# 125-row transfers laid as 112 rows and 13, and transfers with 128 outermost, in every stage of a graph and expert network

## The chip, the core and the metric

The kernel runs on one core of a Trainium2 chip. The metric is the device time of one execution in microseconds, as the median of several runs. TensorE multiplies matrices; VectorE (DVE), ScalarE (ACT) and GpSimd (POOL) work on tiles of up to 128 partitions; SyncE (SP) issues transfers. Transfers between the main memory (HBM) and the tiles in SBUF are issued by instructions of SyncE, ScalarE or GpSimd, wait in a queue of the issuer, and are carried out by 16 DMA engines. A transfer adds to a semaphore when it has landed; other engines wait for a count of it.

## What is computed

12500 nodes with 256 numbers each pass through four blocks, each on a layer norm of x, all in float32:

```python
x = x + L0_gnn(layernorm(x), W_self, W_neigh, src, dst)
x = x + L0_ffn(layernorm(x), ...)         # 8 experts, all of them for each node
x = x + L1_gnn(layernorm(x), edge_weight, W_rel, b_rel, W_root, gamma, beta, src, dst)
x = x + L1_ffn(layernorm(x), ...)         # routed, the best expert of 8, capacity 1.25

def L0_gnn(feat):                         # 212500 edges, sorted by dst
    h_self, h_neigh = feat @ W_self, feat @ W_neigh
    h_sparse = keep_32_largest_of_each_row(h_neigh)
    return h_self + segment_sum(h_sparse[src], dst) / max(degree, 1)

def L0_ffn(x):
    w = softmax(mean(x) @ Wr + br)
    h = relu(bn(x @ W1[e] + b1[e])); h = relu(bn(h @ W2[e] + b2[e]))
    return sum_e(w[e] * (h @ Wo[e] + bo[e]))

def L1_gnn(x):
    agg = segment_sum(x[src] * edge_weight, dst)
    out = agg @ W_rel.T + b_rel + x @ W_root.T
    out = relu(batchnorm_over_nodes(out))
    return relu(out + x)

def L1_ffn(h):                            # an expert: relu(h @ w1 + b1) @ w2 + b2
    probs = softmax(h @ gate_w + gate_b); e = argmax(probs)
    return probs[e] * expert[e](h) where the node has a slot, else 0
```

## The kernel before

The nodes are taken in 25 groups (`G`) of 500 (`GRP`), a group as `PER` = 4 subtiles of `SUB` = 125 rows, one row to a partition. The edges are taken in 208 blocks of 1024. The stages follow one another; each is a block of its own, at whose end the engines meet, and its results pass through tables in HBM.

**First stage** (`first_linear`, 0 to 468 us). For each group: load x (L326), layer norm (VectorE, and ScalarE for the root, `a_dev`, L400), transposes and a product with [W_self | W_neigh] on TensorE into four PSUM banks `hp`. ScalarE copies them to `a_h`: the left half, added to x by VectorE, is the table `xs` ("x plus self"). VectorE takes the 32 largest of the right half in four rounds of eight (MAX8 L526, then `a_left`, L533), GpSimd turns what is left into `a_mask` (L467) and multiplies it with the right half into `a_kept` (L471), which is stored as the table `kept`. VectorE writes `a_left` only when GpSimd has read it. On the side the stage loads one raw 256x256 matrix of an expert in each group and splits it into two parts (the dense stage uses them), zeroes the table `sum0`, and plans in two steps, of 152 and 298 us on, which blocks of edges touch which window of nodes (L549 to L577 on VectorE, two reductions over the partitions on GpSimd, L482 and L486).

What SyncE issues in each group g, in this order: the load of x for g+2 (`load_x`, L326), the raw matrix (`load_raw`, L332), the store of x plus self of g-1 (`store_xs`, L338), the second half of the kept rows of g-2 (`store_kept`, L344), zeros for a group's sums (`zero_sums`, L320), the first half of the kept rows of g-1. `a_kept` is one buffer of four subtiles; `kept_out[0]` and `kept_out[1]` tell when its halves have been stored, and GpSimd waits for them before it writes (L471). x has a ring of three, `a_h` of two.

All loads and stores of 125-row tiles but those of the routing stage and of `sum0` are laid "(j p) d -> p j d": partition p holds rows p, 125+p, 250+p, 375+p of the group, and a transfer has runs of 1 KB. Matrices and column tables are laid "(k p) n -> p k n", one transfer for both halves k, with 128 outermost.

**Dense stage** (`dense_layer`, 468 to 3253). GpSimd gathers the kept rows of each edge from HBM, 128 rows a gather (L697, 1664 of them, in a ring two blocks deep); TensorE adds them up by one-hot matrices (L730) and the window is added to `sum0`. Once a group's sums are complete, SyncE loads them and `xs` (L916, L917; `load`), VectorE adds (L1172 on), and TensorE runs the eight experts on the group's columns (L966, L1002). The results x2 and its layer norm `x_normed` are stored (`store_normed`, L921 and L923) and `sum1` is zeroed for the next stage (L926).

**Second sum** (`second_sum`, 3253 to 5387). 1664 gathers of x_normed rows (L1414), the weighted sums by TensorE (L1441), each window read from `sum1`, added to and written back by SyncE. When a group is complete, ScalarE's queue loads its sums (L1480) and x_normed (L1481), TensorE turns them into columns (L1451) and multiplies with W_rel and W_root, and ScalarE's queue stores the output columns (L1493) as the table `oT`.

**Routing** (`column_stats` and `route`, 5387 to 5657). A batch norm over the nodes, gates and expert slots. `route` loads its row tables in pairs already: `PARTS = ((0, 112), (112, SUB))`, laid "(p j) d -> p j d", so that partition p holds rows 4p to 4p+3 and a run is 4 KB. Its load of `oT` (L1736) is one transfer of both halves; `back()` (L1790) transposes every fourth column of `rT` to get such rows.

**Experts** (`experts`, 5657 to 6272). The rows of each expert are loaded in tiles of 256 slots (L2083), as "(s p) w -> p s w", and go through w1 and w2 on TensorE.

What follows are the functions that the change touches, first_linear's among them.

Of the kernel before, what the change touches and what calls it, by code (L numbers as in the profile page):

```python
# [28 lines left out]
D = 256  # L29
# [3 lines left out]
GRP = SUB * PER  # L33
CH = 8
# [164 lines left out]
def first_linear(nc, A, M, T, S, P, sem, W):  # L199
    G, NB = P.groups, P.blocks  # L200
    with ExitStack() as life:
# [15 lines left out]
        h = sb("a_h", [SUB, 2, PER, 2 * D])  # L217
# [3 lines left out]
        kept = sb("a_kept", [SUB, PER, D])  # L221
# [22 lines left out]
        x_first = [sem(f"a_x_first{j}") for j in range(PER)]  # L244
# [17 lines left out]
        kept_out = [sem(f"a_kept_out{n}") for n in range(PER // 2)]  # L262
# [41 lines left out]
        with nc.Block() as block:  # L304

            @block.sync
            def _(sp):
                for j in range(PER):
                    sp.dma_start(x[:, 0, j, :], A["x"][j * SUB:(j + 1) * SUB, :]).then_inc(x_first[j], 16)
                sp.dma_start(w[:, :, :], A["w_first"].rearrange("(k p) n -> p k n", p=128)).then_inc(consts_in, 16)  # L310
                sp.dma_start(x[:, 1, :, :], rows_of(A["x"], 1)).then_inc(x_in, 16)
                sp.dma_start(dst_i[:, :], A["dst"]).then_inc(edges_in, 16)
                sp.dma_start(T["src"][:, :], A["src"]).then_inc(edges_in, 16)
                sp.wait_ge(x_in, 16)
                sp.dma_start(x[:, 2, :, :], rows_of(A["x"], 2)).then_inc(x_in, 16)
                sp.wait_ge(set_up, 4)

                def zero_sums(g):
                    rows = M["sum0"][bass.ds(g * GRP, GRP) if not isinstance(g, int) else slice(g * GRP, g * GRP + GRP), :]
                    sp.dma_start(rows.rearrange("(p j) c -> p (j c)", j=PER), zeros[0:SUB, 0:PER * (D + 1)]).then_inc(zeroed, 16)  # L320

                def load_x(g):

                    apart(sp, x_in, (g - 1) * 16, S["started"])
                    apart(sp, hp_done, (g - (XRING - 1)) * PER, S["started"])
                    sp.dma_start(half(x, g), rows_of(A["x"], g)).then_inc(x_in, 16)  # L326

                def load_raw(g, m):

                    apart(sp, raw_in, (g - 1) * 16, S["started"])  # L330
                    apart(sp, rest_done, g, S["started"])
                    sp.dma_start(half(raw, g), A[f"L0_ffn_{names[m]}"][bass.ds(expert_of(g, m), 1), :, :].rearrange("e (k p) n -> p (e k) n", p=128)).then_inc(raw_in, 16)  # L332

                def store_xs(g):

                    apart(sp, h_done, g * PER + 2 * PER, S["started"])
                    apart(sp, xs_out, g * 16, S["started"])
                    sp.dma_start(rows_of(M["xs"], g), half(h, g)[:, :, 0:D]).then_inc(xs_out, 16)  # L338
# [21 lines left out]
                for m, (start, end) in enumerate(((2, E0), (E0, 2 * E0), (2 * E0, G - 2))):  # L360
                    with sp.Fori(start, end) as g:
# [7 lines left out]
                store_kept(G - 2, 1)  # L369
                store_kept(G - 1, 0)  # L370
                store_kept(G - 1, 1)
                sp.wait_ge(xs_out, 16 * G)
                for n in range(PER // 2):
# [1988 lines left out]
```

## Time and profile before

| | us |
|---|---|
| median of 3 runs | 6285.6 (6284.05 to 6285.78) |
| the profiled execution | 6273.21 |
| its span | 6271.7 |
| TensorE busy | 4968.6 (79%) |
| GpSimd busy | 4123.2 (66%) |
| VectorE busy | 3150.0 (50%) |
| ScalarE busy | 2062.2 (33%) |
| moved by DMA | 806.57 MB, mean 129 GB/s |

The shares are means over stages with different limits; the stages have to be read one by one. A table of stretches gives each engine's busy time and the share of time that the 16 DMA engines worked, beside the rate. A timeline gives each instruction's start and length, and in brackets the idle time before it with what ended it. For a queue (SPq, ACTq) the length of an issue is the time that the issuing engine spent on it, not that of the transfer.

### The profile page before, as it was taken

Reading aid. Unit: us, or ns where it says so; the run is one execution under the profiler, and the core shown is the slowest. Engines: PE = TensorE matmul, PEld = TensorE weight load, DVE = VectorE, ACT = ScalarE, POOL = GpSimd, SP = SyncE. Lnnn points to the kernel's source line nnn. Section 1 sums busy time; section 2 is a strip of 40 time slices with the busy share of each in tenths; the row PEclk is TensorE's granted clock in tenths of the full one; section 3 lists DMA queues with packets and bytes.
Section 4 is the critical chain, followed back from the end, with each engine's and each line's share of the span. In section 5 each row is a group of like instructions: output and inputs, shape, how many; then the busy total and the mean of one; then the engine's idle time right before and its main releaser. Section 6 shows DMA issues by size and latency. Waiting matters only on the chain. (4 is left out here: it accounts for less than half of the span.)

```text
span 6271.7 us, 110264 instructions
## 1 busy us (share of the span) xinstructions
PE 4968.6 (79%) x24380; PEld 4063.6 (65%) x24381; DVE 3150.0 (50%) x8505; ACT 2062.2 (33%) x3728; POOL 4123.2 (66%) x4306
## 2 busy tenths in 40 slices
PE   7664999999999999999966666666666666668998
PEld 3333788888888888888854444444444444557998
DVE  7772556565656565656543333333333333456666
ACT  3320445454545554445430000000000000445665
POOL 3446777777777777776517777777777777164554
PEclk8776999999999999999987877888888888658999
DMA  3333444444444444444424555555555555783211
GB/s 135 127 122 93 112 120 117 121 117 120 117 119 118 121 112 124 113 122 112 104 86 137 157 157 150 157 152 157 157 157 158 154 156 155 203 230 110 70 57 38
DMA packets 464767, 806.57 MB, mean 129 GB/s; under 512 B 83980, under 2 KB 333649, under 8 KB 464585
## 3 DMA queue, kind: packets, MB, share of 16 engines
q0 software_dynamic: 212096, 505.03, 31.4%
q1 hardware_dynamic: 215831, 244.40, 12.3%
q10 hardware_dynamic: 36658, 55.44, 2.5%
q14 instruction: 156, 1.28, 0.1%
q8 instruction: 26, 0.43, 0.0%
HBM read 606.84 MB, written 199.97 MB: 129 GB/s over the span
## 5 line engine op out<-in xcount | busy, mean ns | idle before, releaser
L697 POOL DMA_INDIRECT b_rows<-kept_rows,b_index x1664 | 1714.3, 1030 | 705.8 <-issue 441.6
L1414 POOL DMA_INDIRECT c_rows<-x_normed,c_index x1664 | 1579.9, 949 | 648.4 <-issue 476.7
L1441 PE MATMUL c_sum_ps<-c_rows,c_sel 128*128 128x256 f32 x3328 | 1092.1, 493 | 795.4 <-DMA c_rows<-x_normed,c_index 507.4
L1441 PEld LDWEIGHTS c_sum_ps<-c_rows,c_sel 128*128 128x128 f32 x3328 | 800.9, 249 | 1092.8 <-issue 487.6
L1105 ACT ACTIVATE b_h_part<-b_h_ps,b_shift,b_g 128x500 fp32r<-128x500 f32 x800 | 613.3, 767 | 901.5 <-PE b_h_ps L970 900.0
L730 PE MATMUL b_sum_ps<-b_rows,b_sel 128*128 x3328 | 791.2, 390 | 102.0 <-DVE b_sel L776 53.5
L730 PEld LDWEIGHTS b_sum_ps<-b_rows,b_sel 128*128 128x128 f32 x3328 | 638.2, 194 | 223.9 <-issue 127.4
L1245 DVE TENSOR_TENSOR b_h_part<-b_h_full,b_h_part 128x500 fp32r<-128x500 f32 x800 | 532.3, 679 | 490.7 <-ACT b_h_full L1105 372.2
L1002 PE MATMUL b_y_ps<-first_of_Wo,b_h_part 128*128 128x256 f32 x3200 | 655.9, 298 | 61.8 <-DVE b_h_part L1245 58.4
L1485 ACT ACTIVATE c_sums_columns<-c_t_ps 128x500 f32<-128x500 f32 x50 | 27.0, 585 | 1895.4 <-PE c_t_ps L1451 1864.8
L1516 DVE TENSOR_TENSOR c_win<-c_sum_ps,c_so_far 128x256 f32<-128x256 f32 x208 | 88.3, 424 | 1074.2 <-PE c_sum_ps L1441 783.7
L1105 ACT ACTIVATE b_h_full<-b_h_ps,b_shift,b_g 128x500 f32<-128x500 f32 x800 | 612.7, 766 | 0.0
L1002 PEld LDWEIGHTS b_y_ps<-first_of_Wo,b_h_part 128*128 128x128 f32 x3200 | 520.7, 194 | 76.8 <-issue 57.3
L1237 DVE SCALAR_TENSOR_TENSOR b_acc<-b_y_ps,b_gate,b_acc 125x256 f32 (+1 forms) x800 | 347.1, 478 | 386.4 <-PE b_y_ps L1002 386.4
L1526 DVE TENSOR_SCALAR c_sel<-c_at_base,dst_of_edge,c_weight 128x128 f32<-128x128 f32 x1664 | 448.1, 358 | 41.0 <-DVE c_at_base L1521 39.0
L1002 PE MATMUL b_y_ps<-rest_of_Wo,b_h_part 128*128 128x256 f32 x1600 | 458.9, 287 | 0.0
L776 DVE TENSOR_TENSOR b_sel<-b_at_base,dst_of_edge 128x512 f32<-128x512 f32 x416 | 272.2, 692 | 156.6 <-PE b_sum_ps L730 108.5
L966 PE MATMUL b_h_ps<-b_x_part,first_of_W 128*128 128x500 f32 x800 | 314.9, 394 | 7.6 <-issue 6.3
L966 PE MATMUL b_h_ps<-b_h_part,first_of_W 128*128 128x500 f32 x800 | 315.3, 394 | 0.1
L1002 PEld LDWEIGHTS b_y_ps<-rest_of_Wo,b_h_part 128*128 128x128 f32 x1600 | 311.5, 195 | 4.7
L966 PE MATMUL b_h_ps<-b_h_part,rest_of_W 128*128 128x500 f32 x800 | 311.2, 389 | 0.0
L966 PE MATMUL b_h_ps<-b_x_part,rest_of_W 128*128 128x500 f32 x800 | 311.1, 389 | 0.0
(252 smaller groups left out, 7549.4 us busy)
## 6 DMA issues: line engine op xcount, KB each, us to landing
sum<-b_win POOLq DMA_DIRECT2D x208, 128.5 KB
b_rows<-kept_rows,b_index POOLq DMA_INDIRECT x1664
c_rows<-x_normed,c_index POOLq DMA_INDIRECT x1664, 2.9
c_so_far<-sum SPq DMA_DIRECT2D x208, 128.0 KB, 2.3
sum<-c_win SPq DMA_DIRECT2D x208, 128.0 KB
expert_rows<-c_zeros ACTq DMA_DIRECT2D x32, 520.0 KB, 4.5
f_w<-in_L_ffn_w POOLq DMA_DIRECT2D x16, 1024.0 KB, 8.0
f_rows<-expert_rows SPq DMA_DIRECT2D x49, 260.0 KB
```

What stands on the lines that cost most here:

```text
L697: nc.gpsimd.indirect_dma_start(out=rows[:, r % 2, j, 0:D], out_offset=None, in_=table, in_offset=bass.IndirectOffsetOnAxis(ap=index[:, r, ...
L730: nc.tensor.matmul(bank, sel[:, j, :], block[:, j, :], start=j == 0, stop=j == CH - 1).then_inc(rows_used, 1)
L776: nc.vector.tensor_tensor(sel[:, h * half:(h + 1) * half, :], at_base[:, :].unsqueeze(1).to_broadcast([128, half, WIN]), column_of(T["dst" ...
L966: nc.tensor.matmul(banks[m][:, 0:GRP], w[:, e, k, m * 128:(m + 1) * 128], parts[0][:, k, :], start=k == 0 and w is weight[0], stop=False)
L1002: last = nc.tensor.matmul(to, h2[h][:, k, j * SUB:j * SUB + 128], wo[w][:, e, k, :], start=k == 0 and n == 0, stop=k == KD - 1 and n == 2)
L1105: nc.scalar.activation(to[:, m, 0:GRP], ps[m][:, 0:GRP], ACT.Relu, bias=shift[name][:, e, m:m + 1], scale=cols[name]["g"][:, e, m:m + 1]). ...
L1237: nc.vector.scalar_tensor_tensor(out=slot_of(acc, g, j), in0=part, scalar=gate[:, j, e:e + 1], in1=slot_of(acc, g, j), op0=ALU.mult, op1=A ...
L1245: nc.vector.tensor_tensor(rest[:, m, 0:GRP], h_full[layer][:, m, :], first[:, m, 0:GRP], ALU.subtract).then_inc(rest_done, 1)
L1414: nc.gpsimd.indirect_dma_start(out=rows[:, r, j, :], out_offset=None, in_=M["xl"], in_offset=bass.IndirectOffsetOnAxis(ap=index[:, r, j:j ...
L1441: nc.tensor.matmul(sum_ps[:, r % 2, 0:D], sel[:, r % 2, j, :], rows[:, r, j, :], start=j == 0, stop=j == CH - 1).then_inc(rows_used, 1)
L1516: nc.vector.tensor_tensor(win[:, :], bank, so_far[:, :], ALU.add).then_inc(win_out, 1)
L1526: last = nc.vector.tensor_scalar(sel[:, r % 2, j, :], at_base[:, :], column_of(T["dst"], b * CH + j), column_of(weight, b * CH + j), ALU.i ...
```

## The change

`PARTS` and `LANDED` (32, what a pair adds to a semaphore) move to the top of the file and are used in all stages.

- Every load and store of a 125-row tile in the first, the dense and the second stage becomes two transfers, of rows 0 to 111 and 112 to 124, laid as "(p j) d", with runs of 4 KB. Which row of a group stands on which partition changes with it, everywhere alike. Counts in waits go from 16 to 32 a group.
- `a_h` is laid so that its left half of a group is one run; `a_kept` is doubled. A group's kept rows are stored whole, one group later than the first half was (g-2 in group g), with one semaphore `kept_out` instead of two; GpSimd waits for the store of two groups back.
- In the first stage's group the zeros go ahead of the store of x plus self. The first group of x is loaded by two transfers in place of four.
- The raw matrices, the stores and loads of the table `oT` become two transfers each, one for each k, with 128 rows outside.
- `back()` reads contiguous columns, since the rows are laid "(p j)" from the second sum on. The experts' rows are loaded as "(p s) w", one run for the two slots of a partition.

The core of the diff:

```diff
-        h = sb("a_h", [SUB, 2, PER, 2 * D])
+        h = sb("a_h", [SUB, 2, 2, PER, D])
-        kept = sb("a_kept", [SUB, PER, D])
+        kept = sb("a_kept", [SUB, 2, PER, D])
...
-        def rows_of(dram, g, first=0, count=PER):
+        def rows_of(dram, g):
-            at = g * GRP + first * SUB
-            return dram[slice(at, at + count * SUB) if isinstance(g, int) else bass.ds(at, count * SUB), :].rearrange("(j p) d -> p j d", p=SUB)
+            at = g * GRP
+            return dram[slice(at, at + GRP) if isinstance(g, int) else bass.ds(at, GRP), :].rearrange("(p j) d -> p (j d)", j=PER)
...
-                for j in range(PER):
-                    sp.dma_start(x[:, 0, j, :], A["x"][j * SUB:(j + 1) * SUB, :]).then_inc(x_first[j], 16)
+                for low, high in PARTS:
+                    sp.dma_start(whole(x[:, 0, :, :], low, high), rows_of(A["x"], 0)[low:high]).then_inc(x_first, 16)
...
-                    sp.dma_start(half(raw, g), A[f"L0_ffn_{names[m]}"][bass.ds(expert_of(g, m), 1), :, :].rearrange("e (k p) n -> p (e k) n", p=128)).then_inc(raw_in, 16)
+                    of_expert = A[f"L0_ffn_{names[m]}"][bass.ds(expert_of(g, m), 1), :, :].rearrange("e r n -> (e r) n")
+                    for k in range(KD):
+                        sp.dma_start(half(raw, g)[:, k, :], of_expert[k * 128:(k + 1) * 128, :]).then_inc(raw_in, 16)
...
-                def store_kept(g, n):
-
-                    apart(sp, kept_out[n], g * 16, S["started"])
-                    apart(sp, kept_done, g * PER + (2 * n + 2), S["started"])
-                    sp.dma_start(rows_of(M["kept"], g, 2 * n, 2), kept[:, 2 * n:2 * n + 2, :]).then_inc(kept_out[n], 16)
+                def store_kept(g):
+
+                    apart(sp, kept_out, g * LANDED, S["started"])
+                    apart(sp, kept_done, g * PER + PER, S["started"])
+                    for low, high in PARTS:
+                        sp.dma_start(rows_of(M["kept"], g)[low:high], whole(of_group(kept, g), low, high)).then_inc(kept_out, 16)
...
-                    store_xs(g - 1)
-                    if not isinstance(g, int) or g > 1:
-                        store_kept(g - 2, 1)
-                    zero_sums(g)
-                    store_kept(g - 1, 0)
+                    zero_sums(g)
+                    store_xs(g - 1)
+                    if not isinstance(g, int) or g >= 2:
+                        store_kept(g - 2)
...
-                    apart(pool, kept_out[j // 2], g * 16, S["started"])
-                    nc.gpsimd.tensor_tensor(kept[:, j, :], mask[:, :], slot_of(h, g, j)[:, D:2 * D], ALU.mult).then_inc(kept_done, 1)
+                    if not isinstance(g, int) or g > 1:
+                        apart(pool, kept_out, (g - 1) * LANDED, S["started"])
+                    nc.gpsimd.tensor_tensor(slot_of(kept, g, j), mask[:, :], of_group(h, g)[:, 1, j, :], ALU.mult).then_inc(kept_done, 1)
...
-                    sp.dma_start(sums[:, :, :], group_rows(M["sum0"], g)).then_inc(sums_in, 16)
-                    sp.dma_start(xs[:, :, :], group_rows(M["xs"], g)).then_inc(sums_in, 16)
+                    for low, high in PARTS:
+                        sp.dma_start(sums[low:high, :, :], group_rows(M["sum0"], g)[low:high]).then_inc(sums_in, 16)
+                    for low, high in PARTS:
+                        sp.dma_start(xs[low:high, :, :], group_rows(M["xs"], g)[low:high]).then_inc(sums_in, 16)
...
-                    act.dma_start(o[:, :, :], M["sum1"][bass.ds(g * GRP, GRP), :].rearrange("(j p) d -> p j d", p=SUB)).then_inc(o_in, 16)
-                    act.dma_start(xl[:, :, :], M["xl"][bass.ds(g * GRP, GRP), :].rearrange("(j p) d -> p j d", p=SUB)).then_inc(o_in, 16)
+                    for to, table in ((o, "sum1"), (xl, "xl")):
+                        for low, high in PARTS:
+                            act.dma_start(to[low:high, :, :], M[table][bass.ds(g * GRP, GRP), :].rearrange("(p j) d -> p j d", j=PER)[low:high]).then_inc(o_in, 16)
...
-                    act.dma_start(M["oT"][:, bass.ds(g * GRP, GRP)].rearrange("(k p) n -> p k n", p=128), half(oT, g)).then_inc(oT_out, 16)
+                    for k in range(KD):
+                        act.dma_start(M["oT"][k * 128:(k + 1) * 128, bass.ds(g * GRP, GRP)], half(oT, g)[:, k, :]).then_inc(oT_out, 16)
...
-                            last = nc.tensor.transpose(u[:, j, k * 128:(k + 1) * 128], rT[:, k, :].rearrange("p (n j) -> p j n", j=PER)[:, j, :], T["ident"][:, :])
+                            last = nc.tensor.transpose(u[:, j, k * 128:(k + 1) * 128], rT[:, k, j * SUB:(j + 1) * SUB], T["ident"][:, :])
...
-                    sp.dma_start(half(rows, q), M["buf"][bass.ds(first_slot, TOK), :].rearrange("(s p) w -> p s w", p=128)).then_inc(rows_in, 16)
+                    sp.dma_start(half(rows, q), M["buf"][bass.ds(first_slot, TOK), :].rearrange("(p s) w -> p s w", p=128)).then_inc(rows_in, 16)
```

What moves on the queues is seen best in the order of instructions. SyncE's queue in the first stage, in the loop over the groups of the matrix Wo, from the store of x plus self to the end of the group, before (ISA and REGISTER_ALU are waits and address arithmetic):

```order
L338 DMA x_plus_self<-a_h 125x4x256
L87 ISA x2
L344 ISA
L344 DMA kept_rows<-a_kept 125x2x256
L320 ISA
L320 DMA sum<-a_zeros 125x1028
L87 REGISTER_ALU
L344 DMA kept_rows<-a_kept 125x2x256
```

The same place now, from the last transfer of zeros on:

```order
L335 DMA sum<-a_zeros 13x1028
L89 REGISTER_ALU x2
L357 ISA
L357 REGISTER_ALU
L357 DMA x_plus_self<-a_h 112x1024
L357 ISA
L357 DMA x_plus_self<-a_h 13x1024
L89 ISA x2
L364 ISA
L364 REGISTER_ALU
L364 DMA kept_rows<-a_kept 112x1024
L364 ISA
```

The zeros now stand ahead of x plus self, the two stores of half a group have become one pair (its 13 rows follow the last line), and a group has ten transfers in place of six.

ScalarE's queue in the second sum, where the rows of a complete group are loaded, before:

```order
L87 ISA
L1480 ISA
L1480 DMA c_group_sums<-sum 125x4x256
L1481 DMA c_group_normed<-x_normed 125x4x256
L1484 REGISTER_ALU
L1485 ACTIVATE c_sums_columns<-c_t_ps 128x500
```

and now:

```order
L89 ISA
L1507 ISA
L1507 DMA c_group_sums<-sum 112x1024
L1507 ISA
L1507 DMA c_group_sums<-sum 13x1024
L1507 DMA c_group_normed<-x_normed 112x1024
L1507 DMA c_group_normed<-x_normed 13x1024
L1510 REGISTER_ALU
L1511 ACTIVATE c_sums_columns<-c_t_ps 128x500
```

Four issues stand ahead of the first copy of columns in place of two. The order of the computing instructions is the same on all engines.

## Rows read from the trace of the kernel before

**Rows 1.** The table of stretches: us, busy of PE, PEld, DVE, ACT, POOL, clock, DMA share, GB/s.

```profile
320.00:469.00 149.00, 88.86 (x225) 44.32 (x224) 106.29 (x448) 44.54 (x99) 61.06 (x76) 0.75 0.35 122
469.00:611.00 142.00, 56.80 (x154) 39.95 (x155) 25.81 (x67) 6.41 (x16) 95.39 (x97) 0.64 0.41 98
611.00:3120.00 2509.00, 2424.13 (x13105) 2107.70 (x13104) 1469.89 (x3327) 1241.77 (x1948) 1831.72 (x1775) 0.99 0.47 117
3260.00:5341.00 2081.00, 1289.37 (x4049) 910.50 (x4049) 670.69 (x2328) 77.93 (x138) 1575.68 (x1660) 0.82 0.52 156
5392.00:5570.00 178.00, 145.59 (x676) 138.65 (x676) 114.23 (x329) 112.11 (x202) 60.00 (x50) 0.52 1.05 291
```

**Rows 2.** The costliest groups: line, engine, operation; busy, mean ns; idle before, its releaser.

```profile
L1414 POOL DMA_INDIRECT c_rows<-x_normed,c_index x1664 | 1579.9, 949 | 648.4 <-issue 476.7
```

**Rows 3.** Timeline of SyncE's queue, one group of the first stage: start, length, instruction.

```profile
215.28 1.10 SPq L326 DMA_DIRECT2D a_x<-in_x  x1
216.91 6.79 SPq L332 DMA_DIRECT2D a_raw<-in_L_ffn_W  x1
...
225.10 3.52 SPq L344 DMA_DIRECT2D kept_rows<-a_kept  x1
...
233.02 0.90 SPq L326 DMA_DIRECT2D a_x<-in_x  x1
```

**Rows 4.** Waits of the first stage: us in all, how many, the longest.

```profile
POOL a_kept L471 <- DMA kept_rows<-a_kept: 169.9, 38, 7.4
...
DVE a_left L533 <- POOL a_mask L467: 50.2, 16, 8.2
```

**Rows 5.** Timeline of ScalarE, five of the 25 a_dev, one to a group.

```profile
24.69 0.29 ACT L400 ACTIVATE a_dev<-a_mean_var,a_eps 125x4 f32<-125x4 f32 x1
...
134.97 0.30 ACT L400 ACTIVATE a_dev<-a_mean_var,a_eps 125x4 f32<-125x4 f32 x1 [0.52 <-DVE a_mean_var L508]
...
298.09 0.30 ACT L400 ACTIVATE a_dev<-a_mean_var,a_eps 125x4 f32<-125x4 f32 x1 [0.57 <-DVE a_mean_var L508]
320.79 0.29 ACT L400 ACTIVATE a_dev<-a_mean_var,a_eps 125x4 f32<-125x4 f32 x1
...
422.81 0.29 ACT L400 ACTIVATE a_dev<-a_mean_var,a_eps 125x4 f32<-125x4 f32 x1
```

**Rows 6.** Timeline of VectorE around the first step of the planning.

```profile
152.85 0.27 DVE L549 TENSOR_SCALAR base_of_block<-a_over_partitions 128x208 f32<-128x208 f32 x1
...
154.83 0.43 DVE L526 MAX8 a_top<-a_hp 125x8 f32<-125x256 f32 x1 [0.30 <-DVE a_blocks_diagonal L553]
...
180.98 0.09 DVE L533 MATCH_VALUE_LOAD a_left<-a_top,a_hp 125x8 f32 x1 [8.23 <-POOL a_mask L467]
```

**Rows 7.** Timeline of SyncE's queue and GpSimd at the end of the first stage.

```profile
443.84 17.19 SPq L344 DMA_DIRECT2D kept_rows<-a_kept  x3
...
458.07 0.72 POOL L471 TENSOR_TENSOR a_kept<-a_mask,a_h 125x256 f32<-125x256 f32 x1 [7.42 <-DMA kept_rows<-a_kept]
...
467.61 0.37 SPq L903 DMA_DIRECT2D b_b<-in_b_columns  x1
```

**Rows 8.** DMA issues by size: transfer, queue, count, KB each, us from issue to landing.

```profile
expert_rows<-c_zeros ACTq DMA_DIRECT2D x32, 520.0 KB, 4.5
```

**Rows 9.** Timeline of the dense stage's start: the last early load, VectorE's first sum.

```profile
588.75 0.31 SPq L916 DMA_DIRECT2D b_sums<-sum  x1
...
601.30 0.17 DVE L1172 TENSOR_SCALAR b_deg<-b_sums 125x4 f32<-125x4 f32 x1 [37.26 <-DMA b_xs<-x_plus_self]
```

**Rows 10.** Timeline of SyncE's queue at the end of the dense stage.

```profile
3240.66 0.26 SPq L923 DMA_DIRECT2D x_normed<-b_xl  x1
...
3253.04 0.38 SPq L1378 DMA_DIRECT2D c_weight<-in_edge_weight  x1
```

**Rows 11.** Timeline of ScalarE's queue and TensorE, the last group of the second sum.

```profile
5360.46 0.54 ACTq L1480 DMA_DIRECT2D c_group_sums<-sum  x1
...
5371.62 1.92 PE L1451 MATMUL c_t_ps<-identity,c_group_sums 125*128 125x125 f32 x8 [14.93 <-DMA c_group_normed<-x_normed]
```

More of the change, by code:

```diff
@@ L33 @@
 GRP = SUB * PER
+PARTS = ((0, 112), (112, SUB))
+LANDED = 16 * len(PARTS)
 CH = 8
@@ L242, in first_linear @@
         hp = [pb(f"a_hp{j}", [128, 512]) for j in range(PER)]
-        x_first = [sem(f"a_x_first{j}") for j in range(PER)]
+        x_first = sem("a_x_first")
         x_in = sem("a_x_in")
@@ L261, in first_linear @@
         kept_done = sem("a_kept_done")
-        kept_out = [sem(f"a_kept_out{n}") for n in range(PER // 2)]
+        kept_out = sem("a_kept_out")
         xs_out = sem("a_xs_out")
@@ L318, in zero_sums @@
                 def zero_sums(g):
-                    rows = M["sum0"][bass.ds(g * GRP, GRP) if not isinstance(g, int) else slice(g * GRP, g * GRP + GRP), :]
-                    sp.dma_start(rows.rearrange("(p j) c -> p (j c)", j=PER), zeros[0:SUB, 0:PER * (D + 1)]).then_inc(zeroed, 16)
+                    for low, high in PARTS:
+                        sp.dma_start(rows_of(M["sum0"], g)[low:high], zeros[low:high, 0:PER * (D + 1)]).then_inc(zeroed, 16)
                 def load_x(g):
-                    apart(sp, x_in, (g - 1) * 16, S["started"])
+                    apart(sp, x_in, (g - 1) * LANDED, S["started"])
@@ L325, in load_x @@
                     apart(sp, hp_done, (g - (XRING - 1)) * PER, S["started"])
-                    sp.dma_start(half(x, g), rows_of(A["x"], g)).then_inc(x_in, 16)
+                    for low, high in PARTS:
+                        sp.dma_start(whole(half(x, g), low, high), rows_of(A["x"], g)[low:high]).then_inc(x_in, 16)
                 def load_raw(g, m):
-                    apart(sp, raw_in, (g - 1) * 16, S["started"])
+                    apart(sp, raw_in, (g - 1) * (16 * KD), S["started"])
@@ new lines, in store_xs @@
+                    for low, high in PARTS:
+                        sp.dma_start(rows_of(M["xs"], g)[low:high], whole(of_group(h, g)[:, 0, :, :], low, high)).then_inc(xs_out, 16)
+                def store_kept(g):
+                    apart(sp, kept_out, g * LANDED, S["started"])
+                    apart(sp, kept_done, g * PER + PER, S["started"])
+                    for low, high in PARTS:
+                        sp.dma_start(rows_of(M["kept"], g)[low:high], whole(of_group(kept, g), low, high)).then_inc(kept_out, 16)
@@ L360, in _ @@
                 for m, (start, end) in enumerate(((2, E0), (E0, 2 * E0), (2 * E0, G - 2))):
+                    if start < 2:
+                        group(start, m)
+                        start += 1
                     with sp.Fori(start, end) as g:
@@ L368, in _ @@
                 store_xs(G - 1)
[L369 to L373, printed above, removed]
-                    sp.wait_ge(kept_out[n], 16 * G)
-                sp.wait_ge(zeroed, 16 * (G + 2))
+                for g in range(G - 2, G):
+                    store_kept(g)
+                sp.wait_ge(xs_out, LANDED * G)
+                sp.wait_ge(kept_out, LANDED * G)
+                sp.wait_ge(zeroed, LANDED * G + 32)
             @block.scalar
@@ L488, in _ @@
                 groups_of(pool, 2, lambda g: group(g, 2))
-                for n in range(PER // 2):
-                    for j in (2 * n, 2 * n + 1):
-                        keep(G - 1, j)
+                for j in range(PER):
+                    keep(G - 1, j)
                 pool.wait_ge(rest_done, G + 1)
@@ L893, in group_rows @@
             at = g * GRP
-            return dram[bass.ds(at, GRP) if not isinstance(g, int) else slice(at, at + GRP), :].rearrange("(j p) d -> p j d", p=SUB)
+            return dram[bass.ds(at, GRP) if not isinstance(g, int) else slice(at, at + GRP), :].rearrange("(p j) d -> p j d", j=PER)
         with nc.Block() as block:
@@ L937, in _ @@
                     zero_sums(g)
-                sp.wait_ge(x2_out, 16 * G)
-                sp.wait_ge(xl_out, 16 * G)
-                sp.wait_ge(sum1_zeroed, 16 * G)
+                sp.wait_ge(x2_out, LANDED * G)
+                sp.wait_ge(xl_out, LANDED * G)
+                sp.wait_ge(sum1_zeroed, LANDED * G)
             @block.gpsimd
@@ L1735, in load @@
                         sp.wait_ge(x3_done, g - LOADS + 1)
-                    sp.dma_start(oT[:, r, :, :], M["oT"][:, g * GRP:(g + 1) * GRP].rearrange("(k p) n -> p k n", p=128)).then_inc(o_in[r], 16)
+                    for k in range(KD):
+                        sp.dma_start(oT[:, r, k, :], M["oT"][k * 128:(k + 1) * 128, g * GRP:(g + 1) * GRP]).then_inc(o_in[r], 16)
                     for to, table, landed in ((xl, "xl", xl_in), (x2, "x2", x2_in)):
```

54 lines of the change are left out of this document (32 added, 22 removed).

## The prediction

> **What bounds the kernel now.** Read the stretches first [rows 1]. In the first stage (0 to 468 us) no compute engine is full: VectorE is busy 106 of the last 149 us, TensorE 89, and the sixteen DMA engines show a share of 0.35 at 122 GB/s. The dense stage (611 to 3120) is TensorE's: 2424 us busy out of 2509. The second sum (3260 to 5341) is GpSimd's: it issues 1664 gathers of 0.949 us each with about 0.3 us between them [rows 2], so 1664 x 1.25 = 2080 us, the whole stretch. The routing stage keeps the DMA engines full (share 1.05, 291 GB/s). So a share of 1 and 290 GB/s can be had on this chip, and the first stage runs at less than half of that although it moves more bytes than anything else it does.
>
> That it is bound by its transfers all the same is seen on the queue that issues them [rows 3]. SyncE's own instructions take long: 6.79 us for one load of a raw matrix, 3.52 us for a store of kept rows; such an issue takes 0.3 to 0.5 us when nothing stands in its way. From one a_x load to the next are 17.74 us. Bytes of a group: x 500 KB, raw matrix 256, x plus self 500, kept 500, zeros 502, together 2258 KB or 2.31 MB; over 17.74 us that is 130 GB/s, the rate of the row. The transfers are at their limit, and the limit is not sixteen engines: 0.35 x 16 = 5.6 engines' worth of work. Nine tenths of the bytes are in transfers whose outer dimension is 125. My reading is that such a transfer runs on 5 of the engines.
>
> The Trainium skill, "DMA: Bandwidth & Descriptors", section "Why a DMA increments its semaphore by 16 and not by 1", says that a transfer uses the largest number of engines up to 16 that divides its slowest dimension on both sides. That would be 5 for 125, 16 for 112, 13 for 13, and 16 already for the transfers with 128 outside, so their split into two would gain nothing. The same page's "Rules for kernel authors" speaks against this change: transfers to disjoint parts of the partitions serialize, one should not bother. Taken alone, that rule makes the pairs a cost; it is the second rival below.
>
> What waits for the transfers: GpSimd 169.9 us in 38 waits for the one buffer of kept rows, and through it VectorE 50.2 us for the mask [rows 4].
>
> **First stage, steady part.** The clock of a group is a_dev on ScalarE, 25 of them [rows 5]. From 24.69 to 134.97 seven steps take 110.28 us, 15.75 each. That is the chain ScalarE, VectorE, ScalarE, TensorE with the queues not yet full. From 134.97 to 422.81 sixteen steps take 287.84. With sixteen engines a group's 2.31 MB need about 8 us at 291 GB/s, under 15.75, so the early rate should hold throughout. Two steps have the planning of blocks in them. The first costs VectorE 2.0 us (152.85 to 154.83) and then stalled it 8.23 us because GpSimd, late by its waits, began its reduction late [rows 6]; with GpSimd on time I leave 1.5 us. The second took 22.70 us (298.09 to 320.79) and I leave it whole. New sum: 14 x 15.75 + 15.75 + 2.0 + 1.5 + 22.7 = 262.5, a gain of 25.3 us. Bounds: if TensorE, cold after longer waits, makes it 16.2 a step, the gain is 15 x 0.45 = 7 smaller. If VectorE alone sets it, it is larger: 106.29 us busy in 149 us, at 17.74 a group, is 12.7 us, and with small gaps some 14. I take 15.75, since it was measured in this loop.
>
> The kept buffer is doubled and its store goes one group later, whole. That costs no wait: the store of group g-2 stands behind the store of x plus self on SyncE's queue, and GpSimd needs the buffer a full group (15.75 us) later. SyncE now issues ten transfers a group, at 0.3 to 0.5 us some 4 us, hidden in 15.75. Should issues still take 3 to 7 us, that cover is gone and the group stays at 17.7.
>
> **First stage, end.** After VectorE's last operation GpSimd stands 7.42 us for the store of the buffer, and the last store is out of the queue at 461.03 (443.84 + 17.19), the next stage starting at 467.61 [rows 7]. The 7.42 goes. The last store and its way to the next block should take 2 us less, as a 520 KB transfer with 128 outside lands in 4.5 us [rows 8]. Gain 9.4 us, between 7 and 12. The first loads are two instead of four quarters; gain or loss under 1 us, taken as 0.
>
> **Dense stage.** Its body is TensorE's and stays: 25 groups load and store the same bytes beside it. Two ends are bare. The first load of sums and x plus self is issued at 588.75 and VectorE starts at 601.30, having waited 37.26 [rows 9]: 12.55 us for 1.0 MB. Now there are four issues, the last some 1.7 us after the first, and 4.5 us to landing [rows 8] makes 6.2: gain 6.3. At the end the store of the normed rows goes out at 3240.66, the next stage begins at 3253.04 [rows 10]: 12.38 us for that store and the zeros. Four issues and a landing again, about 6.2: gain 6.2. For both the bounds are 4 and 9.
>
> **Second sum.** Body unchanged, as GpSimd sets it. At its end the last group's rows are loaded from 5360.46, and TensorE starts at 5371.62 after waiting 14.93 [rows 11]: 11.16 us. ScalarE's queue now issues four transfers at 0.54 each, 1.6 us before the last, then 4.5: gain 5.1. Two stores of columns are now two pieces each; each adds a 0.4 us issue before the end: minus 0.8. Net 4.3, between 2 and 7. All 25 groups have this split, but only the last two are behind the last gather.
>
> **Routing and experts.** The column load becomes two transfers of the same bytes, on a stretch that is at 1.05 of the DMA engines: 0, with 4 us either way. TensorE's transposes out of the relu columns read contiguous columns in place of every fourth; the trace has no such row for this line, so 0, with a gain up to 3. Expert rows come as one run of 2080 bytes in place of two of 1040; the loads are almost all hidden behind TensorE: 0, gain up to 3.
>
> **Sum.** 25.3 + 9.4 + 6.3 + 6.2 + 4.3 = 51.5; with about 3 of the small gains, since more of them point down than up, 55. The profiled execution took 6273.21 us (span 6271.7 and 1.5 around it), so it should become 6218. The median of the runs is 6285.6, 12.4 above it; I carry the difference over: 6285.6 - 55 = **6230.6 us**.
>
> **Rivals.** (1) The step falls to VectorE's own rate, about 14.0, because the 15.75 of the first seven steps was itself held up by transfers. Then 15 x 1.75 = 26 more: 6204. For it: the bytes of the early stretch are not fewer. Against it: VectorE already waits for a_dev at times, a chain that no transfer is part of. 10%. (2) The change doesn't do what it says: 125 rows already run on as many engines as 112 and 13, and the first stage is held by something that only the byte count sets. Then the pairs only add issues, the group stays at 17.74, and the one gain is the 7.42 at the stage's end and perhaps 2.5 of the stall of 8.23: about 10, so 6276. This is what the skill's rule on disjoint parts would give. Against it: the routing stage loads with 112 and 13 and reaches 291 GB/s. 6%. (3) Slower: transfers that were on few engines now stand before the gathers' packets on all sixteen. In the dense stage the gather ring is two blocks deep, and TensorE has 85 us of idle in 2509 [rows 1], so it has no room. Five transfers of 0.51 MB a group at 291 GB/s hold every engine for 1.75 us each; 125 of them are 219 us of delayed gathers. If over a quarter of that (0.44 us a transfer, 55 us) reaches TensorE, the gain is gone; at one half the kernel is at 6285.6 - 55 + 110 = 6340. Against it: a gather needs all engines, and today it is delayed by the crowded ones for longer. 4%.
>
> **How the numbers follow.** Forecast 80% (6215 to 6246 by the bounds), rivals 10, 6 and 4%. The range of 6200 to 6250 takes in the forecast's bounds and the first rival. What a measurement of this kernel can tell from no change is about 0.2%, 12.6 us, so 6276 counts as the same. Faster 90%, same 6%, slower 4%.
>
> **What would show it.** Right: SyncE's issues in the first stage all under 1 us, GpSimd's wait for kept rows gone, steps of a_dev near 15.75 to the end, the DMA share of the stage no higher but the rate near 145 GB/s, the second stage starting 35 us earlier, and three ends of about 6 us. The gather spacing 1.25 us and TensorE's time in the dense stage unchanged. Wrong: issues still of several us; a_dev steps well off 15.75, which mis-sizes the largest term; TensorE waiting for gathered rows in the dense stage.

## The result: 6224.2 us, and the profile after

The changed kernel takes 6224.19 us as the median of 4 runs (6218.45 to 6226.91), the kernel before 6284.83 in the same comparison. The ratio is 0.9904, 95% interval 0.9887 to 0.9921, so some 60 us less. The forecast was 6230.6. The profiled execution went from 6273.21 to 6218.45 us, its span from 6271.7 to 6217.0.

The table of stretches of the changed kernel, in the order and the columns of [rows 1]:

```profile
280.00:420.00 140.00, 99.36 (x256) 49.70 (x256) 119.13 (x503) 49.65 (x111) 66.45 (x80) 0.79 0.41 128
422.00:565.00 143.00, 61.87 (x172) 43.71 (x173) 28.72 (x79) 7.43 (x18) 95.31 (x99) 0.65 0.41 97
565.00:3065.00 2500.00, 2408.10 (x13041) 2093.33 (x13041) 1467.79 (x3316) 1236.53 (x1940) 1820.95 (x1774) 0.99 0.47 117
3210.00:5290.00 2080.00, 1313.99 (x4056) 912.80 (x4056) 668.95 (x2321) 77.77 (x138) 1573.09 (x1658) 0.81 0.54 156
5341.00:5520.00 179.00, 140.78 (x686) 132.82 (x686) 117.99 (x336) 111.53 (x202) 61.53 (x50) 0.54 1.06 295
```

In the first stage VectorE is now busy 119 of 140 us, against 106 of 149: an engine has come near to being the bound there. The DMA share has risen from 0.35 to 0.41, while the rate rose from 122 to 128 GB/s only. The two stretches hold different work; over the same sixteen steps (134 to 390 us, before 135 to 423) the share rose from 0.37 to 0.45 and the rate from 129 to 140 GB/s.

SyncE's queue in the first stage of the changed kernel, one group (start, length, instruction; x2 is a pair), answers to [rows 3]:

```profile
202.76 0.90 SPq L342 DMA_DIRECT2D a_x<-in_x  x2
210.05 0.96 SPq L350 DMA_DIRECT2D a_raw<-in_L_ffn_W  x2
211.21 0.88 SPq L335 DMA_DIRECT2D sum<-a_zeros  x2
214.44 0.89 SPq L357 DMA_DIRECT2D x_plus_self<-a_h  x2
215.95 0.88 SPq L364 DMA_DIRECT2D kept_rows<-a_kept  x2
217.72 0.90 SPq L342 DMA_DIRECT2D a_x<-in_x  x2
```

No issue here takes longer than 0.96 us for two, where one took 6.79 or 3.52. From 16 us to the end of the stage 95 of 147 issues took over 1 us before, and 1 of 242 does now (1.21 us). The queue now waits for data between its issues and not for the transfers. Two of the 25 a_dev, the ninth and the last, answer to [rows 5]:

```profile
134.19 0.29 ACT L420 ACTIVATE a_dev<-a_mean_var,a_eps 125x4 f32<-125x4 f32 x1
...
390.19 0.29 ACT L420 ACTIVATE a_dev<-a_mean_var,a_eps 125x4 f32<-125x4 f32 x1
```

Sixteen steps between them took 287.84 us before and take 256.00 now. The end of the stage, GpSimd and SyncE's queue, answers to [rows 7]:

```profile
414.45 0.85 POOL L487 TENSOR_SCALAR a_mask<-a_left 125x256 f32<-125x256 f32 x1 [0.19 <-POOL a_kept L492]
415.44 0.72 POOL L492 TENSOR_TENSOR a_kept<-a_mask,a_h 125x256 f32<-125x256 f32 x1
416.25 0.77 SPq L364 DMA_DIRECT2D kept_rows<-a_kept  x2
...
421.86 0.36 SPq L923 DMA_DIRECT2D b_b<-in_b_columns  x1
```

GpSimd's wait of 7.42 us for the buffer is gone (its waits for kept rows in the whole stage went from 169.9 us to 9.6, none over 0.63, and VectorE's for the mask from 50.2 to 1.6, which answers to [rows 4]), and the next stage starts at 421.86 in place of 467.61. The start and the end of the dense stage and the end of the second sum, as timelines, answer to [rows 9 to 11]:

```profile
542.92 0.80 SPq L937 DMA_DIRECT2D b_sums<-sum  x2
543.76 0.75 SPq L939 DMA_DIRECT2D b_xs<-x_plus_self  x2
550.44 0.17 DVE L1197 TENSOR_SCALAR b_deg<-b_sums 125x4 f32<-125x4 f32 x1 [32.11 <-DMA b_xs<-x_plus_self]
...
3194.09 0.77 SPq L947 DMA_DIRECT2D x_normed<-b_xl  x2
3194.91 1.89 SPq L951 DMA_DIRECT2D sum<-b_no_sums  x2
3200.10 0.37 SPq L1403 DMA_DIRECT2D c_weight<-in_edge_weight  x1
...
5310.57 1.10 ACTq L1507 DMA_DIRECT2D c_group_sums<-sum  x2
5311.76 0.78 ACTq L1507 DMA_DIRECT2D c_group_normed<-x_normed  x2
...
5316.78 1.92 PE L1476 MATMUL c_t_ps<-identity,c_group_sums 125*128 125x125 f32 x8 [10.26 <-DMA c_group_normed<-x_normed]
```

From the first issue to the waiting engine: 7.52 us in place of 12.55, 6.01 in place of 12.38, 6.21 in place of 11.16. Three ends, each 5 to 6 us shorter, for the same bytes.

Where the 54.7 us between the two spans come from, stage by stage, from the first instruction of one stage to that of the next:

| stage | before | after | change | forecast |
|---|---|---|---|---|
| first stage | 467.6 | 421.9 | -45.7 | -34.7 |
| dense stage | 2785.4 | 2778.2 | -7.2 | -12.5 |
| second sum, to the first d_dev | 2135.9 | 2136.1 | +0.1 | -4.3 |
| routing and experts | 882.7 | 880.8 | -1.9 | -3 |

The total is the forecast's 55, but its terms aren't: the first stage gave 11 us more, all the others 11 less (9.0 of 19.8). That the two cancel is luck. The median lies 6.4 us under the forecast, because it is 5.7 us above the profiled execution now, and the forecast had carried over the 12.4 of before. The experiments ask for both.

### The profile page after: what moved, and what is told of

It reads as the page before. It is cut to its first block and busy times, and to the rows that moved or that the text cites. A ratio compares the mean times of both kernels' runs of the same rounds, so it can differ in the third digit from the quotient of the medians.

```text
span 6217.0 us, 111070 instructions
## 1 busy us (share of the span) xinstructions
PE 4981.5 (80%) x24380; PEld 4052.1 (65%) x24381; DVE 3151.8 (51%) x8505; ACT 2060.8 (33%) x3728; POOL 4111.2 (66%) x4306
## 3 DMA queue, kind: packets, MB, share of 16 engines
q1 hardware_dynamic: 149978, 244.42, 13.1%
## 5 line engine op out<-in xcount | busy, mean ns | idle before, releaser
L1466 PE MATMUL c_sum_ps<-c_rows,c_sel 128*128 128x256 f32 x3328 | 1117.0, 500 | 767.9 <-DMA c_rows<-x_normed,c_index 579.0
```

What stands on the lines that cost most here:

```text
L1466: nc.tensor.matmul(sum_ps[:, r % 2, 0:D], sel[:, r % 2, j, :], rows[:, r, j, :], start=j == 0, stop=j == CH - 1).then_inc(rows_used, 1)
```

## Experiments

**Two by two: how many rows a transfer has, and how long its runs are.** The first kernel has single transfers of 125 rows, in runs of 4 KB.

```diff
-PARTS = ((0, 112), (112, SUB))
+PARTS = ((0, SUB),)
```

(The routing stage keeps its own pairs.)

> The changed kernel with one transfer of 125 rows in place of each pair in the first, dense and second stage; the runs of 4 KB, the doubled kept buffer and the order of transfers stay. Theory (a transfer with 125 outermost runs on 5 engines, and that is what the change lifts): the long issues of SyncE are back (3 to 7 us), the ends of stages take 11 to 12 us again, and the step of a_dev lies between 16 and 17.7, since long runs may cost an engine less per byte. In all some 20 to 45 us above the changed kernel: 6245 to 6270. Rival (the run length of 4 KB in place of 1 KB is what counts): as the changed kernel, 6224, with steps of 15.7.

Measured: 6265.41 us (ratio to before 0.9967, interval 0.9955 to 0.9978). SyncE's queue in its first stage, and the start of its dense stage:

```profile
318.01 0.28 SPq L342 DMA_DIRECT2D a_x<-in_x  x1
318.82 1.83 SPq L350 DMA_DIRECT2D a_raw<-in_L_ffn_Wo  x2
320.85 3.10 SPq L335 DMA_DIRECT2D sum<-a_zeros  x1
...
567.77 0.30 SPq L937 DMA_DIRECT2D b_sums<-sum  x1
568.45 0.26 SPq L939 DMA_DIRECT2D b_xs<-x_plus_self  x1
579.65 0.17 DVE L1197 TENSOR_SCALAR b_deg<-b_sums 125x4 f32<-125x4 f32 x1 [37.26 <-DMA b_xs<-x_plus_self]
```

Issues of 2 to 3 us are back, shorter than before and than the expected 3 to 7, and the start takes 11.88 us again. The sixteen steps of a_dev take 263.5 us (16.5 each), the stage 446.8. Of the 24.9 us that the changed kernel's first stage is shorter, 14.1 lie behind the last a_dev (31.7 us against 45.8), where nothing covers a slow store. The next kernel has the pairs, and runs of 1 KB for x, x plus self and kept rows.

```diff
         def rows_of(dram, g):
-            return dram[...].rearrange("(p j) d -> p (j d)", j=PER)
+            return dram[...].rearrange("(j p) d -> p j d", p=SUB)
```

> The changed kernel with the first stage's loads of x and stores of x plus self and kept rows laid by 125 rows (runs of 1 KB) as before, but still in pairs of 112 and 13 rows; the other stages as changed. Theory (number of engines): first stage within 5 us of the changed kernel's 422 us, issues under 1.5 us, 6220 to 6230. Rival (run length): steps of 17.7 from the ninth group on, stage at 450 us or more, 6255.

Measured: 6223.6 us, first stage 423.1. The third has neither, but the doubled buffer.

> First stage alone: runs of 1 KB and one transfer of 125 rows each, so both properties as before the change, but the kept buffer doubled and its store a group later as changed; all other stages as changed. Theory: the transfers bind again, steps of 17.7 in the steady part, GpSimd no longer waits for kept rows, stage at 455 to 465 us, 6255 to 6265. Rival (the doubled buffer and the later store make the gain): stage at 422 to 430, 6224 to 6232.

Measured: 6275.83 us; first stage 472.6, sixteen steps in 289.8 us (18.1 each). The stage lies some 8 us above the expected 455 to 465, and GpSimd still waits 69.2 us for kept rows, which the doubled buffer was expected to end. The stages side by side, one trace each:

| first stage, us | runs of 4 KB | runs of 1 KB |
|---|---|---|
| 112 + 13 rows | 421.9 | 423.1 |
| 125 rows | 446.8 | 472.6 |

With pairs the run length is worth nothing beyond the spread (traces with the changed first stage take 420.2 to 422.8 us). Without them it is worth 26. What the pairs bring is 25 us or 50. The doubled buffer, its later whole store and the zeros' new place bring no gain without them: 472.6 against 467.6 of before.

The single packets in the traces show the number of engines themselves. Over the sixteen steps of the kernel before, five or six packets were under way at once for 87% of the time, and there was hardly a moment without any; with 125 rows in runs of 4 KB it was five for 78% of the time. In the changed kernel there are ten or more for 48% of the time and none for 38%: the transfers now come in bursts, with pauses. The packets also show what the run length does where five engines bind: one of 1 KB took 48 ns on average in the kernel before (21 GB/s for an engine), one of 4 KB 164 ns with single transfers (25 GB/s).

**The buffer alone.** The changed kernel with one kept buffer, its store in the same turn:

```diff
-        kept = sb("a_kept", [SUB, 2, PER, D])
+        kept = sb("a_kept", [SUB, PER, D])
...
-                    if not isinstance(g, int) or g >= 2:
-                        store_kept(g - 2)
+                    store_kept(g - 1)
```

> The changed kernel with one kept buffer: GpSimd waits for the pair that stores the group before, which SyncE now issues in the same group's turn, as one pair and not as halves. Theory: the store of a pair takes some 4 us of a 15.7 us step in which GpSimd is busy for half, so 0 to 10 us are lost, mostly at the planning steps and the end: 6224 to 6234. Rival (the buffer is what frees the stage): steps of 17 or more, 6255.

Measured: 6230.0 us, but the first stage takes 421.3, no longer than with two buffers; GpSimd's waits for the store come to 3.3 us in all. What is longer than in the changed kernel lies in later stages, whose code is the same (dense stage 2785.0 us in place of 2778.2; from d_dev to the experts' first product 291.8 us here, 281.8 to 290.2 in the others). The buffer brings nothing once the store is fast.

**Is it the number of engines?** The cut is moved by one row in the first stage, from 112 to 113:

```diff
-    PARTS = ((0, 112), (112, SUB))
+    PARTS = ((0, 113), (113, SUB))
```

> The changed kernel with the first stage's pairs cut at 113 in place of 112, so 113 rows and 12. Nearly the same bytes in each part. Theory (the number of engines is the largest up to 16 that divides the outermost dimension; 113 is prime, so one engine): one engine has to move most of the 2 MB of a group. An engine did some 130 / 5.6 = 23 GB/s before, so a step is some 80 us and the first stage 1900 to 2100 us, the kernel 7700 or more. Rival (any pair of transfers that is worked on side by side does it): 6224, steps of 15.7.

Measured: 7623.23 us. SyncE's queue, and the table of a stretch of 500 us in the first stage:

```profile
1030.14 16.48 SPq L366 DMA_DIRECT2D kept_rows<-a_kept  x2
1047.51 17.43 SPq L344 DMA_DIRECT2D a_x<-in_x  x2
1065.47 0.97 SPq L352 DMA_DIRECT2D a_raw<-in_L_ffn_W  x2
1066.64 17.16 SPq L337 DMA_DIRECT2D sum<-a_zeros  x2
```

```profile
1000.00:1500.00 500.00, 102.30 (x215) 49.21 (x213) 96.94 (x404) 43.03 (x96) 49.21 (x59) 0.59 0.09 32
```

One row more in the first part and a step takes 72 us in place of 15.7, at 32 GB/s and a DMA share of 0.09, which is 1.4 of the 16 engines; one packet alone was under way for 92% of this stretch. The split as such brings nothing; the divisor does. 113 is prime. The first stage takes 1824.6 us, somewhat under the expected 1900 to 2100, the rest is unchanged.

**Which stages.** Two kernels, each a mixture of the two kernels' functions: the changed first stage with all else as before, and the reverse.

```diff
-def first_linear(...):   # of the kernel before
+def first_linear(...):   # of the changed kernel
```

> The kernel before with the changed first stage alone. By the two profiles that stage went from 467.6 to 421.9 us, so 6285 - 46 = 6239. If the dense stage's body (2639.4 us from VectorE's first sum to the last store before, 2643.7 after) is slower by the changed transfers, it is 2639 here; if that is chance, it may be anything from 2638 to 2645.

Measured: 6228.14 us (ratio 0.9917, 0.9903 to 0.9931). The first stage takes 421.1 us, the dense body 2639.4. That is 51 us under the kernel before in the same comparison, where 46 were expected.

> The changed kernel with the first stage of before. By the ends of stages alone (5.0, 6.4 and 5.0 us shorter in the profile) it would be 6285 - 16 = 6269. With what was given back in the dense body (4.3) and at the end of the second sum (5): 6278. The dense body is 2643 to 2644 if the changed transfers slow it.

Measured: 6274.35 us (ratio 0.999, 0.9981 to 0.9999). The dense body takes 2650.5 us, 6 us more than expected. The second sum takes 2132.1, the shortest of all traces. So the first stage is worth 0.83% and all the rest 0.1%. The wait of TensorE for gathered rows in 2500 us of the dense body, in the kernel before, in the one with the first stage alone, and in the changed kernel (total, count, longest):

```profile
PE b_sum_ps L730 <- DMA b_rows<-kept_rows,b_index: 12.2, 8, 4.0
```

```profile
PE b_sum_ps L750 <- DMA b_rows<-kept_rows,b_index: 11.1, 6, 4.2
```

```profile
PE b_sum_ps L750 <- DMA b_rows<-kept_rows,b_index: 18.1, 12, 4.1
```

The extra waits stand 6 to 8 us behind a load of sums. Waits in that place come to 2.5 us in the kernel before and 1.4 with the first stage alone, but to 7.8 to 10.8 us in each of the eleven traces whose dense stage has other transfers. One of them, in the changed kernel:

```profile
1822.71 0.92 SPq L937 DMA_DIRECT2D b_sums<-sum  x2
1823.82 0.82 SPq L939 DMA_DIRECT2D b_xs<-x_plus_self  x2
1824.73 1.71 SPq L951 DMA_DIRECT2D sum<-b_no_sums  x2
...
1829.74 2.00 PE L750 MATMUL b_sum_ps<-b_rows,b_sel 128*128 x8 [1.66 <-DMA b_rows<-kept_rows,b_index]
```

**Whole matrices and columns.** The transfers with 128 outermost as one again:

```diff
-                    for k in range(KD):
-                        sp.dma_start(half(raw, g)[:, k, :], of_expert[k * 128:(k + 1) * 128, :]).then_inc(raw_in, 16)
+                    sp.dma_start(half(raw, g), of_expert.rearrange("(k p) n -> p k n", p=128)).then_inc(raw_in, 16)
```

and likewise both transfers of the column table.

> The changed kernel with the transfers of raw matrices and of the column table whole again, one for both halves with 128 outermost. Theory (they run on 16 engines either way): within 5 us of the changed kernel, 6224, perhaps 1 us less for two issues saved on ScalarE's queue at the second sum's end. Rival (the split in halves brings the routing stage's 3 us): 3 us or more above.

Measured: 6219.6 us (ratio 0.9903, 0.9888 to 0.9918); first stage 422.8. That part of the change does nothing: transfers with 128 rows outside gain nothing by a split.

**Long runs beside the gathers.** The single transfers of 4 KB runs had a long dense body too (2651.5 us), which put the blame on the runs. The dense stage in pairs with runs of 1 KB:

```diff
         def group_rows(dram, g):
-            return dram[...].rearrange("(p j) d -> p j d", j=PER)
+            return dram[...].rearrange("(j p) d -> p j d", p=SUB)
```

> The changed kernel with the dense stage's loads, stores and zeros laid by 125 rows (runs of 1 KB) as before, still in pairs. In all seven traces with runs of 4 KB there the stage's body (VectorE's first sum to the last store of normed rows) takes 2643.7 to 2651.5 us, in the two with runs of 1 KB 2639.4, and TensorE waits for gathered rows 18 to 20 us in place of 11 to 12. Theory (long runs stand ahead of the gathers' packets on an engine): body 2638 to 2641, wait 11 to 13 us, while the ends stay at 7.5 and 6 us: the stage 2774, the kernel 5 to 9 us under the changed one, 6216 to 6219. Rival (sixteen engines taken at once, or more transfers, cost it): body 2644 to 2650, 6224.

Measured: 6226.58 us, body 2650.1, wait for gathered rows 19.3 us in 12. A miss: short runs in pairs do it as well. The same edit in the second sum's loads:

> The changed kernel with the second sum's loads laid by 125 rows (runs of 1 KB), in pairs, and with them the strided transposes of the routing stage; the rest as changed. The 5 us that the last load gains were given back between the last gather and that load (20.1 and 20.7 us in the traces with runs of 1 KB, 22.6 to 24.2 in the others) and by TensorE at its lower clock. Theory (the layout does that): 21 us to the load, 17.3 behind it, the stage 2131 to 2132 in place of 2136, kernel 6219 to 6220. Rival (chance of the clock or more issues): 23 us or more, 2135 to 2136, kernel 6224.

Measured: 6221.97 us; 23.6 us from the last gather to the load, the stage 2136.5. A miss too.

> Both of these together, and raw matrices and the column table as whole transfers with 128 outermost: pairs everywhere, runs of 4 KB in the first stage alone. If runs of 4 KB cost the gathers' stages what the traces suggest: 6210 to 6215, faster than both kernels. If not: 6220 to 6224.

Both together, with the raw matrices and the column table whole again. Measured: 6225.25 us, body 2647.2, as with the runs of 4 KB; 6210 to 6215 was a miss.

**Pairs where nothing covers them.** The dense stage's transfers as before, but for the first group's loads and the last group's stores.

```diff
+        WHOLE = ((0, SUB),)
...
+                    parts = PARTS if isinstance(g, int) and g == 0 else WHOLE
...
+                def of_last(g):
+                    return PARTS if isinstance(g, int) and g == G - 1 else WHOLE
```

> The changed kernel with the dense stage's transfers as before (one of 125 rows, runs of 1 KB), but for the loads of the first group and the stores of the last, which stay pairs. In the traces of all changed dense stages TensorE has extra waits of 0.8 to 2.9 us for gathered rows 7 to 9 us after a load of sums, which the two traces with the old dense stage have once at 1.3 us. Theory (a group's 1.0 MB of loads on sixteen engines at once, or in long runs, holds the gathers up; the old transfers do it least): body 2639 to 2641 us as before, start 7 to 8 us, end 6 us, the stage 2774 to 2776 in place of 2778 to 2785, the kernel 6213 to 6219. Rival (the longer body comes from something else, as the changed start): body 2644 to 2650, kernel 6224.

Measured: 6218.5 us (ratio 0.9899, 0.9882 to 0.9915). The wait in its dense body:

```profile
PE b_sum_ps L750 <- DMA b_rows<-kept_rows,b_index: 14.1, 7, 5.0
```

The body takes 2640.8 us, the start 7.2, the end 6.1, and the stage 2775.2, the shortest of all traces (2778.2 to 2785.0 in the others with pairs at the ends). None of the extra waits behind a load is left (2.0 us in three, as against 2.5 in the kernel before). As a whole kernel it has the lowest ratio, though its interval overlaps that of the changed kernel, so it can't be called faster than that one; than the kernel before it is, by 1.0%.

## Why the prediction was right, and which of its terms were not

**What bounds the first stage: right.** Transfers on 5 of 16 engines held it. The long issues are gone with the pairs (6.79 us to 0.96 for two), come back in part with 125 rows in long runs, and are 16 to 18 us when the cut is at 113; the packets under way at once were five, and one. The Trainium skill, "DMA: Bandwidth & Descriptors", section "Why a DMA increments its semaphore by 16 and not by 1", has the rule of the largest divisor up to 16, and the runs at 113 and 125 rows agree with it: 1.4 engines busy, and 5.6. The Trainium skill, "DMA: Bandwidth & Descriptors", section "Rules for kernel authors", says of transfers to disjoint partition halves that they share the same engines either way. The transfers with 128 rows outside agree with it (6219.6 us whole, 6224.2 in halves). For 125 rows it doesn't hold: there the split itself raised the number of engines.

**The signs it named: the rate and the share missed.** They were to be near 145 GB/s and no higher than before; over the sixteen steps they came to 140 GB/s and 0.45 in place of 0.37. The share rose more than the rate because the packets took longer, one of 1 KB 55 ns on average in place of 48.

**The steady steps: 31.8 us in place of 25.3.** The fifteen steps but the second planning step took 238.0 us, forecast 239.8. The term that was mis-sized is the second planning step, "22.70 us (298.09 to 320.79) and I leave it whole": it takes 17.98 now. The forecast took the stall out of the first planning step and left it in the second. (In another trace of the same first stage, that of the last experiment, this step takes 19.7 us.)

**The end of the first stage: 13.1 us in place of 9.4.** From the last a_dev to GpSimd's last product it is 26.0 us in place of 37.9. The forecast counted the last wait for the buffer, 7.42 us, and left out four smaller ones of GpSimd ahead of it (1.4 to 2.5 us), behind earlier stores of the same buffer. The way from the last product to the next stage gave 1.2 us, forecast 2. One of the four, in the kernel before:

```profile
447.00 0.73 POOL L471 TENSOR_TENSOR a_kept<-a_mask,a_h 125x256 f32<-125x256 f32 x1 [2.21 <-DMA kept_rows<-a_kept]
```

**"It costs no wait" that the buffer is doubled: right, but the buffer wasn't needed.** With pairs one buffer gives the same 421 us.

**The ends of the dense stage: right.** 5.0 and 6.4 us were gained, forecast 6.3 and 6.2. **Its body "stays": wrong.** The step that failed is that 25 groups load and store the same bytes beside the work without a price. The body was 4.3 us longer in the changed kernel's profile and 6 to 12 us in the ten further traces whose body has other transfers than before; the two traces with the old ones agree within 0.1 us. This is the third rival in small: it asked for 0.44 us of each of 125 transfers, and some 0.06 us came (8 us in 125). That it is the form of the stage's transfers is shown by undoing it (2640.8, in one trace). That it is the loads among them is argued from the place of the waits; the zeros, issued right behind the loads, and the stores were undone with them. Why single transfers with long runs do it as well as pairs with short ones is open.

**The end of the second sum: the load right, the sum wrong.** The load took 5.0 us less, forecast 5.1. But the stage as a whole stays at 2136: from the last gather to the load's issue it is 23.8 us in place of 20.2, and from TensorE's start on the last group to the next stage's d_dev 2.0 more. TensorE's clock has a part in both. The last block's sums before, with the row of its stretch (the clock is the number ahead of the DMA share):

```profile
5345.11 1.99 PE L1441 MATMUL c_sum_ps<-c_rows,c_sel 128*128 128x256 f32 x8 [0.67 <-DMA c_rows<-x_normed,c_index]
```

```profile
5345.00:5348.00 3.00, 2.89 (x18) 2.64 (x19) 0.42 (x1) 0.44 (x1) 0.00 (x0) 1.00 0.13 44
```

And in the changed kernel:

```profile
5292.22 3.77 PE L1466 MATMUL c_sum_ps<-c_rows,c_sel 128*128 128x256 f32 x8 [4.86 <-DMA c_rows<-x_normed,c_index]
```

```profile
5292.00:5296.00 4.00, 3.78 (x9) 2.96 (x10) 0.00 (x0) 0.00 (x0) 0.00 (x0) 0.50 0.11 35
```

Eight products take 3.77 us after an idle time of 4.86, at a granted clock of 0.50 (1.2 GHz), and took 1.99 after 0.67, at 1.00 (2.4 GHz). On the last group's columns the clock was 0.69 over 15 us (5316 to 5331) and 0.84 before (5371 to 5386). The lower clock has the larger part in the longer way to the load: counted from the last gather's issue these sums start only 0.6 us later than before (5.4 us in place of 4.8), but take 1.8 us more, and the first transposes behind them 1.9 us in place of 1.0. The wait ahead of them is 4 us longer because TensorE has done the block before sooner. What shifts these blocks wasn't found; the layout of the loads is not it (23.6 us to the load, above). The 2.0 us behind the load don't come with the change: in two traces with the same second sum (one kept buffer, and single transfers of 1 KB runs in the first stage) this part takes 17.3 us, as before, and the stage 2135.3 and 2134.7. The transfers of the routing stage, the transposes of contiguous columns and the experts' rows in one run show nothing beyond the spread of these stages between traces of equal code (routing 281.8 to 291.8 us).

**The rivals.** The step did not fall to 14.0: the last five steps took 15.7 us each (311.64 to 390.19 us) with no issue held up, so that chain is the stage's own. The rival by which only bytes count fell with the run at 113 rows. The bounds of the range don't follow from the terms as they stand: all low bounds at once give a gain of 35.3 us and so 6250, not 6246. Nothing rests on it.

## What to carry to other kernels

Look at how long the issues of a queue take: where one needs microseconds, count the rows of its transfers, and lay them so that the outermost dimension has a large divisor up to 16 (112 and 13 for 125; not 113). It pays where a transfer stands bare, at a stage's ends, and where a stage moves more than its engines can; under a bound engine that lives on gathers it costs a little, so change the ends and leave the middle (the dense stage was 3 us shorter for it, the whole kernel not measurably faster than with pairs throughout). Sum a chain from all the waits for the thing that goes, not from the last one.

## What was not expected

- Run length and engine count stand in for one another in the steady part: at 125 rows, runs of 4 KB in place of 1 KB took sixteen steps from 289.8 to 263.5 us. With pairs they take 258.4 and 256.0, and both values come up among traces of the same first stage.
- At 113 rows, where one packet at a time is under way, the issue of a transfer of some 450 KB holds the queue for 16 to 18 us. Long issues on the queue were the outward sign of the shortage of engines.
- A gain of 5 us at a stage's end was given back, in part to TensorE's clock: the same eight products took 3.77 us in place of 1.99.
- What part the sixteen engines at once have in the longer dense body, and what part the long runs, isn't settled: pairs with runs of 1 KB gave a body of 2650.1 and 2647.2 us, single transfers with runs of 4 KB 2651.5, and eight traces with both 2643.7 to 2650.5.
